# Attention softmax: the reciprocal of a step's row sum taken one step later on VectorE

## What was changed

The reciprocal of step g stood at the end of VectorE's step g, behind the copy of the turned tile. It now stands in step g + 1, between that step's masked extremum and its copy. The waits keep their counts: the reciprocal still waits for the exponential of its own step.

```diff
                         V.tensor_tensor_reduce(prob(g % PRING)[:, 0:LK], PS[:, at:at + LK], mask[:, par, :],
                                                rq[:, par, g:g + 1], 3.0e38, ALU.add, ALU.min, smin[:, g:g + 1]).then_inc(masked, 1)
+                    if g <= HK and not (first and g == 0):
+
+                        k = (g - 1) % HK
+                        dve.wait_ge(exp_done, s)
+                        V.reciprocal(rinv[:, k:k + 1], rsum[:, k:k + 1]).then_inc(rinv_ready, 1)
                     if not (first and g < 3):
                         dve.wait_ge(pt_ready, s - 2)
                         if not (first and g < 5):
                             dve.wait_ge(pv_done, s - 4)
                         V.tensor_copy(probT[:, (g - 3) % 2, :], bank(4)).then_inc(pt_main, 1)
-                    if first and g == 1:
-                        dve.wait_ge(exp_done, s)
-                        V.reciprocal(rinv[:, 0:1], rsum[:, 0:1]).then_inc(rinv_ready, 1)
-                    if g < HK and not (first and g == 0):
-
-                        dve.wait_ge(exp_done, s + 1)
-                        V.reciprocal(rinv[:, g:g + 1], rsum[:, g:g + 1]).then_inc(rinv_ready, 1)
-                        if g % GU == 1:
-                            nb, u = (b, 1) if g == 1 else ((b + 1) % HB, 0)
-                            dve.wait_ge(qhi_ready, h * (QUADS + 1) + b * UNITS + g // GU + 2)
-                            dve.sem_inc(dve_past, 1)
-                            lower_q(u, ds(nb * (HQ * SEQ) + u * GU * D, NS * D))
+                    if g < HK and g % GU == 1:
+                        nb, u = (b, 1) if g == 1 else ((b + 1) % HB, 0)
+                        dve.wait_ge(qhi_ready, h * (QUADS + 1) + b * UNITS + g // GU + 2)
+                        dve.sem_inc(dve_past, 1)
+                        lower_q(u, ds(nb * (HQ * SEQ) + u * GU * D, NS * D))
```

## What the kernel has to compute

```python
scores = jnp.einsum('bqhd,bkhd->bhqk', q, k_all) * SCALE
scores = jnp.where(valid[:, None, None, :], scores, -1e+30)
probs = jax.nn.softmax(scores, axis=-1)
o = jnp.einsum('bhqk,bkhd->bqhd', probs, v_all)
```

## Baseline

| What | Value |
|---|---|
| Median of three runs | 1268.01 us |
| Profiled execution, its own time | 1267.51 us |
| Span of the profiled execution | 1265.5 us |
| TensorE matmul busy | 1232.9 us (97%) |
| VectorE busy | 804.2 us (64%) |
| ScalarE busy | 789.2 us (62%) |
| GpSimd busy | 749.0 us (59%) |
| TensorE on the chain that ended last | 84% of the span |
| Reciprocals (L1631) | 254 recorded, 41.6 us busy, 164 ns each, 110.5 us idle before them |
| GpSimd idle before L610, ended by the reciprocal | 65.3 us |

### One profiled run, no edit

One profiled execution on the slowest core, in us unless ns is written; L12 is line 12 of the kernel. 1 busy time (PEld: TensorE's weight loads), 2 busy tenths in 40 slices (PEclk: granted clock), 3 DMA queues, 4 the chain that ended last, 5 costly groups with the idle time before them and its releaser, 6 DMA issues.

```text
span 1265.5 us, 28738 instructions
## 1 busy us (share of the span) xinstructions
PE 1232.9 (97%) x7378; PEld 1036.5 (82%) x7378; DVE 804.2 (64%) x1725; ACT 789.2 (62%) x2258; POOL 749.0 (59%) x884
## 2 busy tenths in 40 slices
PE   7899999999999999999998999999999999999998
PEld 6678889999999987866776888898999999888756
DVE  5976667667766776952329766676676677655422
ACT  5676677777777774432336666777787777744320
POOL 4344468888888874433233444588888888754330
PEclk9999999999999999999999999999999999999999
DMA  6343289999999955306144342889989999534300
GB/s 236 117 134 124 96 231 231 225 234 232 236 237 235 232 146 183 143 1 200 50 145 125 118 136 101 226 225 233 232 231 238 234 233 237 133 111 152 90 31 34
DMA packets 147979, 214.82 MB, mean 170 GB/s; under 512 B 24950, under 2 KB 119480, under 8 KB 142137
## 3 DMA queue, kind: packets, MB, share of 16 engines
q1 hardware_dynamic: 130568, 204.86, 59.7%
q10 hardware_dynamic: 17328, 9.04, 2.5%
HBM read 203.33 MB, written 10.49 MB: 169 GB/s over the span
## 4 chain that ended last, share of the span: by engine, by line
PE 84%; SPq 5%; DVE 3%; issue 3%; ACT 3%; DMA 1%; ACTq 1%; DVEq 0%
PE PS L1130 16%; PE PS L1098 8%; PE PS L1197 5%; PE PS L992 5%; PE PS L990 5%; PE PS L996 5%; PE PS L1188 5%; PE PS L1194 5%; PE PS L1140 4%; PE PS L976 2%; PE PS L1239 2%; PE PS L1063 2%; SPq L464 2%; PE PS L1065 2%; PE PS L1081 2%
## 5 line engine op out<-in xcount | busy, mean ns | idle before, releaser
L624 POOL TENSOR_TENSOR kv_parts<-kv,k_hi 128x544 fp32r<-128x544 f32 x192 | 258.0, 1344 | 55.0 <-ACT k_hi L806 54.9
L1130 PE MATMUL PS<-probT,kv 128*128 128x128 f32 x2048 | 271.9, 276 | 0.0
L584 POOL TENSOR_TENSOR ring_parts<-ring,kv_parts 128x512 fp32r<-128x512 f32 x96 | 126.2, 1320 | 217.4 <-ACT kv_parts L687 189.2
L1130 PEld LDWEIGHTS PS<-probT,kv 128*128 128x128 f32 x2048 | 250.5, 193 | 0.0
L847 ACT ACTIVATE ring<-ring,smin 128x544 f32<-128x544 f32 x192 | 143.0, 745 | 93.2 <-DVE smin L1618 92.8
L1624 DVE COPY probT<-PS 128x512 f32<-128x512 f32 x256 | 175.5, 685 | 5.4 <-PE PS L1098 5.4
L1618 DVE CUSTOM_DVE_ANT_0 ring<-PS,mask,rq 128x544 f32<-128x544 f32 x192 | 149.8, 780 | 41.5 <-PE PS L1086 31.9
L646 POOL TENSOR_TENSOR ring_parts<-ring,kv_parts 128x512 fp32r<-128x512 f32 x64 | 84.1, 1317 | 100.6 <-ACT kv_parts L897 100.6
L612 POOL TENSOR_SCALAR ring<-ring,rinv 128x512 f32<-128x512 f32 x192 | 133.0, 693 | 0.0
L806 ACT ACTIVATE k_hi<-kv 128x544 fp32r<-128x544 f32 x192 | 124.5, 650 | 8.5 <-DMA kv<-k_new 2.8
L1098 PE MATMUL PS<-consts,ring 128*128 128x128 f32 x768 | 116.6, 275 | 2.1 <-DVE probT L1624 1.7
(11 more groups left out here) (219 smaller groups left out, 2790.4 us busy)
## 6 DMA issues: line engine op xcount, KB each, us to landing
kv<-in_kpages SPq DMA_DIRECT2D x512, 128.0 KB, 2.6
kv<-in_vpages SPq DMA_DIRECT2D x512, 128.0 KB
ring<-in_w SPq DMA_DIRECT2D x44, 1024.0 KB, 5.0
v_new<-kv ACTq DMA_DIRECT2D x16, 256.0 KB, 4.6
k_new<-kv ACTq DMA_DIRECT2D x16, 256.0 KB, 2.4
kv<-k_new SPq DMA_DIRECT2D x32, 128.0 KB, 2.6
kv<-v_new SPq DMA_DIRECT2D x32, 128.0 KB
kv<-in_xT SPq DMA_DIRECT2D x8, 256.0 KB, 5.1
```

The costliest lines, as they stand in the source:

```text
L624: nc.gpsimd.tensor_tensor(kbuf_lo(par)[:, :, g, :], kbuf(par)[:, :, g, :], k_hi[:, e % 2, :].rearrange("p (j t) -> p j t", t=PSIZE), ALU.s ...
L1130: mm = nc.tensor.matmul(PS[:, at:at + D], vbuf(bpar)[:, c, gg * D:(gg + 1) * D], probT[:, g % 2, c * P:(c + 1) * P], start=(c == 0 and a = ...
```

## Measured

The kernel needs nearly the same time, 0.32% less.

The kernel after takes 1264.63 us, the median of 7 runs (1262.21 to 1266.54); the kernel before, run beside it, 1268.27 us. The ratio is 0.9968, with a 95% interval of 0.9955 to 0.9980: 0.3% faster. The spans of the two profiled executions are 1262.8 and 1265.5 us.

What follows compares the result with a forecast made beforehand. TensorE was taken to set the pace, and GpSimd's chain to come late once in every four steps. 64 groups x 0.2 us is 13 us, put at 12 us slower: 1280 us, with a range of 1266 to 1291 us.

Steps and rivals of the forecast that it cites:

- TensorE sets the pace: In the attention: TensorE busy 99.97 of 100 us, VectorE 70.18, GpSimd 84.10; VectorE's saved wait matters only if TensorE waits for it.
- the chain behind the late reciprocal: One place every four steps: L624 ends at 261.84 us, 0.2 to 0.3 us late with semaphore, 64 times, 13 us.
- The mechanism: In the attention, a later reciprocal makes GpSimd's scaling and key part late for TensorE's matmul; slower at 0.70.
- difference of two chains: Key part's end at 261.84 us against the present start of its matmul's weight load at 261.66 us: 0.18 us late.
- The other side: GpSimd's chain in time, extremum earlier: TensorE loses 0.08 us less per four-step group, 5 us, 1263 us; chance of faster 0.12.

## Looking back

### Why the prediction was wrong

The prediction was 1280 us with a range from 1266 us, and slower at 0.70; the kernel got faster, to 1264.6 us, below the range.

The main cause of the measured outcome: in two steps of eight VectorE's program had the reciprocal, with its wait for the exponential of its own step, in front of the low part of the queries and so of the next masked extremum. That held the next copy of the turned tile 0.5 us longer than needed (1.18 us from one copy's end to the extremum, and 0.68 us with the two swapped), and TensorE, which must have that copy before it turns the next tile, lost 0.085 us on average in each group of four steps (9.569 us, and 9.484 us after the change). Swapping these two instructions, with every reciprocal left in its own step, gave 1263.2 us against 1269.0 us, and the same 9.484 us a group as the whole change. The other way round, the whole change with that one reciprocal put back ahead of the query part took 9.54 us a group.

- The prediction said that TensorE sets the pace since it is busy for 99.97 of 100 us. Half right: the share is modelled, and it hid waits of 0.03 to 0.1 us for VectorE that come to 1.3 us in the last 15 groups of each half (143.54 us before, 142.26 us after).
- The step that failed was the chain behind the late reciprocal: extremum, reciprocal, scaling (L610, L612), key part (L624), and the third matmul of the scores (L1081). It was said to end 0.18 us behind the start of the matmul's weight load, 0.2 to 0.3 us with the semaphore, and to cost TensorE some 0.2 us in each of 64 groups; it ended 0.11 us ahead of the load (260.88 and 260.99 us), and cost nothing. Counted from the start of the last score matmul, the extremum starts at 0.50 us and not at 0.64, since the query part now runs before the scores are done instead of behind the copy with a gap; the reciprocal ends at 1.36 us and not at 1.58, since it starts 0.70 us after the start of the extremum, beside the readout of its accumulator; and from L610 to L624 it is 0.92 us and not 1.00. That is 0.30 us in all, at 3.83 us instead of 4.13. The weight load is at 3.94 us.
- The mechanism was real, and it has a threshold. With the reciprocal another 0.6 us or so later, behind the copy, TensorE waited 0.5 us for the key part in each group, and the kernel took 1292.1 us. A term of the sum that is the difference of two chains (0.18 us) and smaller than the errors of its parts should not have carried 0.70 of the chances.
- The other side was named with the right mechanism (GpSimd's chain in time, the extremum earlier where it stood behind the wait for the exponential), at 0.08 us a group, 5 us, 1263 us. It was the outcome in the settled loop, but had 0.12 of the chances, and the prediction gives no reason for so few other than its sum for GpSimd's chain. That the total came within 2 us of its 1263 us is in part luck: it had neither the first groups, 3.4 us shorter, nor the groups 2 to 8, 4.8 us longer, and the two nearly cancel.
- Not foreseen was the giving back. The first group of each half got 1.5 and 1.9 us shorter, and groups 2 to 8 then got 4.8 us longer in all, with one wait of 3.5 us for keys. With most of every second page of values not loaded, 5.7 us of the long groups of the kernel after went away and it took 1261.7 us. That points to loads for which TensorE now comes too early; the intervals of cut and uncut kernel overlap, so by time it is not settled.
- Much of the shorter start is the clock and not the change. The kernel before has its granted clock at half speed for about 3 us in both first groups, the kernel after in neither, and in the kernel after without those loads, which has it in both, the first groups take 1.3 us more each (11.57 and 11.55 against 10.25 and 10.26 us). The new order itself gave a few tenths of a us there; the new order in the first sequence of each half alone gave 1.1 us, just at the edge of what was measurable. What brings a stretch at half clock on stays open. It does not explain the gain of the whole kernel: the settled groups have none, and over the runs the mean granted clock is 0.992 to 0.997 before and 0.994 to 0.997 after.

### What to carry to other kernels

In an engine that works in order, look at what stands behind a wait: a tiny instruction whose input is just being computed holds up all that could have started already. Put work whose inputs are long there in front of it; here one swap gave the gain of the whole change, without bringing another chain to its limit. Before pricing a delay that ends close to a limit, compute both chains from the same event, and if the difference is smaller than the gaps you have guessed, give both signs a like chance. A busy share near 100% on an engine with modelled ends doesn't exclude waits: compare the distance between repeats of one instruction, over a whole period of the loop, since the loss may fall on some repeats alone. And look at the granted clock before giving a shorter start to the change: one stretch at half clock moved a group here by 1.3 us, 15 times what the change gained in a settled group.

### What the runs showed of the hardware

- A small instruction costs almost nothing beside its neighbours, and much in front of a wait. The reciprocal of 128x1 is recorded with 0.16 us. Between extremum and copy it put off the copy by 0.08 us (0.78 us behind the extremum's start instead of 0.70). Standing alone ahead of the query part it took 0.32 to 0.38 us from its start to the next start (257.83 to 258.15, 353.59 to 353.97), after some 0.30 us of waiting; with the query part directly behind the copy, that part started 0.09 us before the copy's recorded end.
- GpSimd's small scaling (L610, 128x32) takes 0.57 to 0.69 us in the 64 places of the kernel before where it runs beside VectorE's query part, which reads two tiles, and 0.28 to 0.32 us in the 192 others. In the kernel after the same query part met the large scaling (L612), which took 0.99 to 1.07 us in 60 places instead of 0.69. The Trainium skill, page "SBUF — State Buffer", section "SBUF: two separate sides", says that a VectorE operation with two SBUF inputs and a GpSimd operation share one pair of ports under an exclusive lock, so that the later one is blocked and not merely slowed. The trace agrees in the first case: L610 starts at 258.19 us and ends at 258.87 us, 0.16 us after the query part's end at 258.71 us. In the second case the large scaling is recorded 0.01 us ahead of the query part (256.82 and 256.83 us) and is still the one that got longer, by 0.38 us; so small a gap does not tell which of the two came first.
- A loop end on VectorE costs 0.84 us between the last instruction and the next extremum (358.77 to 359.61 us in the kernel before, 358.80 to 359.64 us with the swap), and TensorE paid for it only where VectorE was already late: the group with the loop end takes 9.67 us in the one and 9.49 us in the other.
- TensorE's granted clock can fall to half in a place in one kernel and not in another with the same matmuls and the same waits ahead of it: 0.50 from 175.5 to 178.5 us in the kernel after without most of every second value page, 1.00 in the kernel after, both behind waits of 0.54 and 1.15 us. In it, four turns took 1.06 us instead of 0.60, eight matmuls by the values 1.92 us instead of 1.06, and the group 1.3 us more.
